# A transformer layer on eight cores: four merged first loads, a normalisation shared by three engines, and a product of two weight matrices formed ahead

## The chip, the cores and the metric

The kernel runs on 8 cores of one Trainium2 chip. No core talks to another. Each core takes a quarter of the queries of one of the two sequences, so all cores run the same program on other data. The time is the device time of the slowest core, in microseconds (us). The engines of a core are TensorE (PE), whose weight loads are listed as PEld, VectorE (DVE), ScalarE (ACT) and GpSimd (POOL); SyncE (SP) issues most of the transfers.

## What is computed

x has the shape (2, 1024, 256). A layernorm feeds a pre-norm decoder block, then come cross-attention to a context of 77 rows and a layer of decision trees, each behind a layernorm and with a residual. The part that the change touches is this:

```python
xn = _ln(x, g_attn, b_attn)                  # x is itself layernormed once before
qkv = (xn @ qkv_w + qkv_b)                   # 16 heads of 16
attn = softmax(q k^T / 4, causal) @ v
attn = attn @ out_w + out_b
x = x + attn
xs = _ln(x, g1, b1); vs = 0
for _ in range(8):                           # ctx = attn
    u = tanh(ctx @ w_ctx + xs @ w_x + b_inl)
    vs = vs + DT * (u - xs - vs); xs = xs + DT * vs
x = x + xs; x = x + ffn(_ln(x, g2, b2))      # 256 -> 1024 -> 256, gelu
# cross-attention: kh = ctx77 Wk + bk, vh = ctx77 Wv + bv, softmax, @ Wo + bo; then the trees
```

## The kernel before, in words

A core owns T = 256 queries (every fourth row of its sequence, `own_x`, two tiles of 128) and needs all 1024 rows as keys (`x_nat`, eight tiles, called pieces in pairs: tiles 0 and 1, 2 and 3, 4 and 5, 6 and 7). Every engine has a program written out by hand, and semaphores alone tie the engines to one another; there is no scheduler, so the order on an engine is the order of its code.

The start. SP issues `own_x`, pieces 0 and 2, Q's weights, and, each behind a wait, K's weights, `causal` and V's weights (L289 to L297); ACT's queue issues `ident`, `vec` and pieces 1 and 3 (L435 to L438), GpSimd's `strip` (L338). DVE forms the mean and variance of each tile (`moments`, L668), ACT the root (`deviations`, L446), DVE the reciprocal (`invert`, L673). Own rows are normalised on DVE (L684), six key tiles on ACT (`normal_keys`, L451) and the last two on DVE. TensorE turns each piece by a product with the identity (`turn_keys`, L992), ACT and DVE scale the turned halves (`scaled_keys`, L457 and L702), and TensorE forms Q (`queries_of`) and K (`keys_of`, L1004). Q and K are kept as a rounded high part and a low part. Q's first high part is made on DVE (L724), which also spreads its heads (L729). `keep_warm` (L976) runs products of a blank tile, whose results nobody reads.

The search and the attention. For each of 16 heads TensorE computes scores and DVE takes row maxima (L737, L742). Behind it runs the softmax in 32 steps of a wide and a late kind, in slots (L1150): in slot j TensorE does `scores` (L1118) for steps 2j-12 and 2j-11 and `weigh` (L1130) for the two before; ACT does the exponentials (L531), GpSimd the mask (L392), after which `weigh` may run. Slot 16 (`CONTEXT_SLOT`, the first without a head of the search) ends with `context_keys` (L1139), slot 17 with `context_values` (L1144), and ACT keeps both in slot 18 (`cross_context`, L539).

After the attention. TensorE multiplies by the output weights twice, once with queries on rows for the residual (L1183) and once with features on rows (L1189). ACT adds the output bias to the second (`ctx_own`, L573), TensorE multiplies it by w_ctx into banks 2 and 3 (L1214), and only then the eight steps begin there (L1232), on top of these sums: their `state` comes from DVE (L810), their tanh from ACT (L588, L591).

```python
            pe.wait_ge(ctx_kept, KT)
            ...
                        mm = pe.matmul(bank(2 + t)[:, m * P:(m + 1) * P], wo3[:, 1, k, m * P:(m + 1) * P],
                                       ctx_own[:, k, t * P:(t + 1) * P], start=m == 0 and k == 0,
```

Later, in the cross-attention, DVE divides each block of sums, adds the value bias (L901) and turns it (L904), three times (`cross_norm`, L882).

Of the kernel before, what the change touches and what calls it, by code (L numbers as in the profile page):

```python
# [51 lines left out]
for _name, _n in [("bq", 2), ("bk", 2), ("bv", KT * 32), ("g_attn", 2), ("b_attn", 2), ("bo", 2), ("g1", 2), ("b1", 2),  # L52
                  ("binl", 2), ("g2", 2), ("b2", 2), ("ffb1", FT), ("xbq", 2), ("xbk", 2), ("xbv", KT * 32),
                  ("parity", 2), ("hmask", 4)]:
    VEC[_name] = (sum(n for _, n in VEC.values()), _n)
# [3 lines left out]
def layer(nc, a, out_t):  # L59
    ctx = ExitStack()  # L60
    with ctx:
# [19 lines left out]
        vec = sb("vec", [P, NVEC])  # L81
        ident = sb("ident", [P, P])
# [4 lines left out]
        rows = sb("rows", [P, 3, D])  # L87
        own_x = sb("own_x", [P, NT, D])
# [12 lines left out]
        offset = sb("offset", [P, KEYS])  # L101
# [3 lines left out]
        wo3 = sb("wo3", [P, 3, KT, D])  # L105
# [23 lines left out]
        xn = sb("xn", [P, NT, D], F32, s_attn)  # L129
# [8 lines left out]
        strip = sb("strip", [P, STRIP], F32, s_attn)  # L138
# [21 lines left out]
        ctx_own = sb("ctx_own", [P, KT, T])  # L160
# [14 lines left out]
        def v_(name, i=0, n=1):  # L175
# [4 lines left out]
        own_in, xk_in, ident_in, vec_in = sem("own_in"), [sem(f"x_in{i}") for i in range(PIECES)], sem("ident_in"), sem("vec_in")  # L180
        w_in = [sem(f"w{n}_in") for n in "qkv"]
        causal_in, strip_in, rows_in, wo3_in, ctx_in, w1_in, w2_in, tree_in = [
            sem(n) for n in ("causal_in", "strip_in", "rows_in", "wo3_in", "ctx_in", "w1_in", "w2_in", "tree_in")]
# [8 lines left out]
        n1_offset, n1_done_act = sem("n1_offset"), sem("n1_done_act")  # L192
# [3 lines left out]
        q_zeroed, q_parted_dve, q_parted_pool = sem("q_zeroed"), sem("q_parted_dve"), sem("q_parted_pool")  # L196
# [7 lines left out]
        op_ps, ctx_ps, ctx_kept, c_ps, c_kept = [sem(n) for n in ("op_ps", "ctx_ps", "ctx_kept", "c_ps", "c_kept")]  # L204

        class Norm:
# [19 lines left out]
        xo_parted, xrz_ready, xo_divided, xo_shifted, xo_ready, xo_ps = [  # L226
            sem(n) for n in ("xo_parted", "xrz_ready", "xo_divided", "xo_shifted", "xo_ready", "xo_ps")]
# [46 lines left out]
        CONTEXT_SLOT = HEADS  # L274
# [694 lines left out]
        def _(pe):  # L969
# [180 lines left out]
            for j in range(SLOTS):  # L1150
# [18 lines left out]
                for s in steps:  # L1169
                    if s >= 2:  # L1170
                        weigh(s - 2)
# [320 lines left out]
```

## Time and profile before

| | |
|---|---|
| runs | 169.71, 169.71 and 169.98 us, median 169.71 |
| profiled execution | 171.59 us, its slowest core spans 169.8 us (core 5) |
| spans of the cores in it | 166.5 to 169.8 us |
| busy on core 5 | PE 154.0 us (91%), PEld 116.1 (68%), DVE 118.5 (70%), ACT 95.3 (56%), POOL 41.4 (24%) |
| chain that ended last | PE 70%, DVE 14%, ACT 6%, DMA 5%, issue 2% |
| moved | 16.50 MB |

The profiled execution's time is 1.79 us above the span of its slowest core (launch and end). A span runs from a core's first instruction to its last. The chain is followed back from the last instruction through whatever released each step. Starts below are in us from the beginning of a core's span. A 128-row fp32 product is listed as two records.

### The profile page before, as it was taken

To read this page: it belongs to the slowest core of one execution; us is meant where nothing else is said; L and a number is where in the kernel's file an instruction comes from. 1 tells how busy PE (TensorE), PEld (TensorE's weight loads), DVE (VectorE), ACT (ScalarE), POOL (GpSimd) and SP (SyncE) were. 2 spreads that over 40 slices of the span, in tenths; PEclk is the share of its full clock that TensorE was granted. 3 is DMA by queue.
4 is the path that set the end of the run, shared out by engine and by line. 5 is a ranking of instruction groups with operands and counts; after the bars stand their busy time and mean duration, and the time that the engine had idled before them with its cause. 6 is when DMAs were issued, how large, how long until landed. Compare 5 with 4: busy or idle time off the path is not lost.

```text
span 169.8 us, 3094 instructions; the slowest of 8 cores (166.5 to 169.8 us)
## 1 busy us (share of the span) xinstructions
PE 154.0 (91%) x1120; PEld 116.1 (68%) x1120; DVE 118.5 (70%) x284; ACT 95.3 (56%) x192; POOL 41.4 (24%) x69
## 2 busy tenths in 40 slices
PE   7629979999999999987999989999899989999993
PEld 2207625787767767655899956888566636999993
DVE  5757556587878894449388879986667994475672
ACT  3347364664465676855877765776534814574450
POOL 7700038583688644620000003000300000000000
PEclk9985799999999999999999999999999999999999
DMA  5846963848575500008999600000000000000001
GB/s 134 183 156 143 309 256 78 195 102 199 125 176 125 126 4 1 4 0 301 280 288 322 293 4 2 4 0 0 0 0 4 0 0 0 4 0 2 4 0 62
DMA packets 6159, 16.50 MB, mean 97 GB/s; under 512 B 1488, under 2 KB 2304, under 8 KB 5248
## 3 DMA queue, kind: packets, MB, share of 16 engines
q1 hardware_dynamic: 5472, 15.59, 32.4%
q10 hardware_dynamic: 640, 0.69, 1.5%
q8 instruction: 9, 0.15, 0.4%
q14 instruction: 6, 0.05, 0.1%
q0 software_dynamic: 32, 0.02, 0.1%
HBM read 11.26 MB, written 0.26 MB: 68 GB/s over the span
## 4 chain that ended last, share of the span: by engine, by line
PE 70%; DVE 14%; ACT 6%; DMA 5%; issue 2%; ACTq 1%; POOL 1%
PE psum L1232 9%; PE psum L1118 5%; PE psum L1069 5%; DMA x_nat<-in_x_nat 5%; PE psum L972 5%; PE psum L1130 5%; PE psum L974 4%; PE psum L973 4%; PE psum L1029 4%; PE psum L1252 4%; PE psum L1259 4%; PE psum L1012 3%; PE psum L979 3%; PE psum L999 2%; DVE st L790 2%
## 5 line engine op out<-in xcount | busy, mean ns | idle before, releaser
L737 DVE CUSTOM_DVE_ANT_0 psum<-psum,causal 128x1024 f32<-128x1024 f32 x16 | 19.9, 1245 | 3.9 <-PE psum L1069 3.9
L979 PE MATMUL psum<-blank 128*128 128x512 bf16 x72 | 20.4, 418 | 1.2 <-DVE minus L664 1.2
L531 ACT ACTIVATE prob_wide<-psum 128x1024 f32<-128x1024 f32 (+3 forms) x16 | 13.8, 865 | 8.8 <-PE psum L1118 7.7
L1232 PE MATMUL psum<-state,wx_step 128*128 128x128 f32 x128 | 16.7, 283 | 0.5 <-DVE state L826 0.3
L1232 PEld LDWEIGHTS psum<-state,wx_step 128*128 128x128 f32 x128 | 15.4, 191 | 1.7 <-DVE state L829 1.1
L742 DVE CUSTOM_DVE_ANT_0 psum<-psum,causal 128x512 f32<-128x512 f32 x16 | 11.5, 716 | 5.6 <-PE psum L1088 5.6
L442 ACT ACT_TABLE_LOAD x10 | 12.8, 1283 | 2.8 <-issue 2.6
L979 PEld LDWEIGHTS psum<-blank 128*128 128x128 bf16 x72 | 7.4, 106 | 8.7 <-issue 2.6
L1118 PEld LDWEIGHTS psum<-q,k 97*128 97x128 f32 x64 | 11.1, 188 | 3.2 <-ACT prob_wide L531 0.9
L1118 PE MATMUL psum<-q,k 97*128 97x512 f32 (+7 forms) x64 | 12.6, 319 | 0.6 <-ACT prob_wide L531 0.4
L1069 PE MATMUL psum<-k_hi,q_apart 128*128 128x512 f32 x32 | 10.9, 421 | 1.4 <-ACT k_hi L467 0.6
L392 POOL TENSOR_TENSOR prob_wide<-prob_wide,seen 128x128 int32<-128x128 int32 x16 | 7.4, 460 | 13.7 <-ACT prob_wide L531 10.4
L855 DVE TENSOR_TENSOR wt_lo<-wt,wt_hi 128x1024 fp32r<-128x1024 f32 x8 | 9.6, 1224 | 1.1 <-ACT wt_hi L608 1.0
L959 DVE SCALAR_TENSOR_TENSOR masked<-psum,silu 128x512 f32<-128x512 f32 x8 | 5.5, 692 | 6.0 <-PE psum L1375 6.0
L972 PE MATMUL psum<-wt_hi,masked_hi 128*128 128x256 f32 x32 | 9.6, 301 | 0.0
L1130 PE MATMUL psum<-prob_wide,vq 128*32 128x256 f32 (+3 forms) x128 | 8.9, 351 | 0.7 <-POOL prob_wide L392 0.7
L972 PE MATMUL psum<-h_hi,wt_hi 128*128 128x256 f32 x32 | 9.2, 287 | 0.3 <-DVE h_lo L915 0.3
L645 ACT ACTIVATE masked_hi<-masked 128x512 fp32r<-128x512 f32 x8 | 5.1, 633 | 7.8 <-PE psum L974 6.6
L973 PE MATMUL psum<-h_lo,wt_hi 128*128 128x256 f32 x32 | 8.9, 278 | 0.0
L973 PE MATMUL psum<-wt_lo,masked_hi 128*128 128x256 f32 x32 | 8.9, 278 | 0.0
L974 PE MATMUL psum<-h_hi,wt_lo 128*128 128x256 f32 x32 | 8.9, 278 | 0.0
L974 PE MATMUL psum<-wt_hi,masked_lo 128*128 128x256 f32 x32 | 8.9, 278 | 0.0
(161 smaller groups left out, 365.4 us busy)
## 6 DMA issues: line engine op xcount, KB each, us to landing
wt<-in_wt SPq DMA_DIRECT2D x4, 1024.0 KB, 16.5
k<-k_hi SPq DMA_DIRECT2D x16, 128.0 KB
w<-in_w SPq DMA_DIRECT2D x2, 1024.0 KB, 7.9
wx<-in_wx SPq DMA_DIRECT2D x1, 1024.0 KB, 9.8
q<-q_hi SPq DMA_DIRECT2D x16, 64.0 KB
k<-k_lo SPq DMA_DIRECT2D x8, 128.0 KB
wqkv<-in_wqkv SPq DMA_DIRECT2D x3, 256.0 KB, 4.0
wo<-in_wo SPq DMA_DIRECT2D x1, 768.0 KB, 8.2
```

What stands on the lines that cost most here:

```text
L442: act.activation(unused[:, column:column + 1], eps, function)
L531: act.activation(prob_of(s, q0), scores_of(s, q0), ACT.Exp, scale=SCALE).then_inc(prob_ready, 1)
L737: dve.tensor_tensor_reduce(scores, scores, causal[:], 1.0, LOW, ALU.add, ALU.max, accum_out=row_max[:, j // 4, j % 4, 1:2]).then_inc(upper ...
L742: dve.tensor_tensor_reduce(bank(lower_bank(j)), bank(lower_bank(j)), causal[:, HALF:SEQ], 1.0, LOW, ALU.add, ALU.max, accum_out=row_max[:, ...
L972: pe.matmul(out, rounded(w_hi), rounded(x_hi), start=start, stop=False, skip_group_check=True)
L973: pe.matmul(out, rounded(w_hi), rounded(x_lo), start=False, stop=False, skip_group_check=True)
L974: return pe.matmul(out, rounded(w_lo), rounded(x_hi), start=False, stop=stop, skip_group_check=True)
L979: pe.matmul(bank(at), blank[:, 0:P], blank[:], start=True, stop=True)
L1069: mm = pe.matmul(bank(6 + c), q_apart[:, m, j % HT, P:T], rounded(k_hi[:, m, c * HALF:(c + 1) * HALF]), start=True, stop=True)
L1118: mm = pe.matmul(place[:, i], k2[0:97, 2 * qd + i, kt * P:(kt + 1) * P], q2[0:97, 2 * qd + i, :, q0:T], start=s % 2 == 0 or i == 0, stop=s ...
L1130: mm = pe.matmul(psum[32 * h:32 * h + 32, 4, q0:T], vq[:, kt, 4 * qd + h], prob_of(s, q0)[:, h // 2, h % 2], start=s % KEYS == 0, stop=s % ...
L1232: mm = pe.matmul(bank(2 + t)[:, m * P:(m + 1) * P], wx_step[:, k, m * P:(m + 1) * P], state[:, n % 2, t, k], start=False, stop=m == KT - 1 ...
```

## The change

1. Loads. `own_x`, the identity, `vec` and `strip` lie side by side in one tensor `first` (774 numbers a row, 396 KB). SP issues all of the start: `first`, `x_nat` in two halves of four tiles, Q's and K's weights in one, then `causal` and V's weights, with no wait between them. ACT's queue and GpSimd's issue none of them.
2. Normalisation. Own rows and tiles 2 and 3 go to ACT, tiles 0 and 1 to GpSimd, tiles 4 to 7 to DVE. DVE waits for whole halves, and for ACT's roots in another order. ACT scales three of the four turned key halves (before two).
3. Q. `queries_of(0)` stands ahead of the keys' turning. ACT makes Q's first high part, GpSimd spreads all its heads.
4. The blank products at the start are 12, 6, 4 and 3 (before 10, 9 and 2); 3 and twice 1 are added ahead of the eight steps.
5. Joint weights. In slot 16 TensorE multiplies the transposed output weights by w_ctx (`joint_weights`) and the output bias by w_ctx (`joint_bias`); DVE keeps both (`wo_ctx`, `c_bias`). `context_keys` and what follows from it move one slot on. After the attention `context` multiplies the turned attention by `wo_ctx`, straight into banks 2 and 3; `ctx_own` and its product with w_ctx are gone.
6. The cross-attention's value bias is added once to the values, on DVE, and no more to the three blocks; `cross_context` loses its copy of the values on ACT.
7. `rows` has a fourth row (512 KB instead of 384), `wo` a fourth matrix (1024 KB instead of 768).

```diff
-            sp.dma_start(own_x[:], a["own_x"]).then_inc(own_in, 16)
-            sp.dma_start(x_nat[:, 0:2], a["x_nat"][:, 0:2]).then_inc(xk_in[0], 16)
...
+            sp.dma_start(first[:], a["first"]).then_inc(first_in, 16)
+            sp.dma_start(x_nat[:, 0:4], a["x_nat"][:, 0:4]).then_inc(x_in[0], 16)
+            sp.dma_start(x_nat[:, 4:8], a["x_nat"][:, 4:8]).then_inc(x_in[1], 16)
+            sp.dma_start(wqkv[:, 0:2], a["wqkv"][:, 0:2]).then_inc(qk_in, 16)
...
+            pool.wait_ge(n1_rs, 2)
+            for kt in range(2):
+                n = NT + kt
+                pool.tensor_scalar(x_nat[:, kt], x_nat[:, kt], mom[:, n, 0:1], rs[:, n:n + 1], ALU.subtract, ALU.mult)\
+                    .then_inc(n1_done_pool, 1)
+            pool.wait_ge(n1_done_pool, 2)
+            pool.wait_ge(q_high, 2)
+            part_queries(0)
+            part_queries(1)
...
             act.activation(sd_own[:], mom[:, 0:NT, 1], ACT.Sqrt, bias=eps).then_inc(n1_sd, 1)
+            normal(0)
+            deviations(0)
             act.wait_ge(n1_turned, 1)
...
             for k in range(KT):
                 act.activation(xn_t[:, k, 0:T], pair_of_blocks(0)[:, k], ACT.Identity, bias=v_("b_attn", k),
                                scale=v_("g_attn", k)).then_inc(xn_ready, 1)
...
+            normal(2)
+            act.wait_ge(q_ps, 1)
+            act.wait_ge(bq_set, 2)
+            keep_queries(0, rounded(q_hi), q_high)
             deviations(2)
...
+            scaled_keys(0, 0)
             deviations(3)
...
             root(n2, 0)
+            keep_context(0)
             root(n2, 1)
...
+            invert(0)
+            dve.wait_ge(x_in[0], 16)
+            statistics(0)
+            statistics(1)
+            invert(1)
+            invert(2)
+            dve.wait_ge(x_in[1], 16)
+            statistics(2)
+            statistics(3)
+            invert(3)
+            normal(2)
+            invert(4)
+            normal(3)
...
+                    dve.wait_ge(joint_ps, 1)
+                    dve.tensor_copy(wo_ctx[:], pair_of_blocks(5)).then_inc(joint_kept, 1)
+                    dve.wait_ge(joint_ps, 2)
+                    dve.tensor_tensor(c_bias[:], bank(7)[:, 0:KT], v_("binl", 0, KT), ALU.add).then_inc(joint_kept, 1)
...
-                for m in range(m0, m1):
-                    bias = v_("xbv", 32 * m, 32).rearrange("p (o c) -> p o c", o=1).to_broadcast([P, 4, 32])
-                    dve.tensor_tensor(by_query(divided[:, m, t * P:(t + 1) * P]), by_query(divided[:, m, t * P:(t + 1) * P]), bias,
-                                      ALU.add).then_inc(xo_shifted, 1)
...
+                if s == AFTER_SEARCH:
+                    pe.wait_ge(joint_kept, 2)
...
+            def joint_weights():
+
+                pe.wait_ge(wo_in, 16)
+                pe.wait_ge(lower_max, HEADS)
+                for i in range(KT):
+                    for k in range(KT):
+                        mm = pe.matmul(pair_of_blocks(5)[:, i], wo[:, 1, k, i * P:(i + 1) * P], wo[:, 2, k], start=k == 0,
+                                       stop=k == KT - 1)
+                mm.then_inc(joint_ps, 1)
+
+            def joint_bias():
+                for m in range(KT):
+                    for k in range(KT):
+                        mm = pe.matmul(bank(7)[:, m:m + 1], wo[:, 2, k, m * P:(m + 1) * P], v_("bo", k), start=k == 0,
+                                       stop=k == KT - 1)
+                mm.then_inc(joint_ps, 1)
...
             attention_out(0, 0)
             attention_out(0, 1)
-            attention_out_by_feature(0)
+            context(0, 0)
+            context(0, 1)
             attention_out(1, 0)
+            context(1, 0)
             attention_out(1, 1)
```

TensorE's order at the start. Before (blank products L979, own rows turned L989, keys turned L999, Q L1041, K L1012):

```order
L979 MATMUL psum<-blank 128x512 x10
L989 MATMUL psum<-ident,xn 128x128 x4
L979 MATMUL psum<-blank 128x512 x9
L999 MATMUL psum<-ident,x_nat 128x128 x4
L979 MATMUL psum<-blank 128x512 x2
L999 MATMUL psum<-ident,x_nat 128x128 x4
L1041 MATMUL psum<-xn_t,wqkv 128x256 x2
L999 MATMUL psum<-ident,x_nat 128x128 x8
L1012 MATMUL psum<-xn_t,wqkv 128x512 x4
```

And now (the identity lies in `first`; blank products L968, own rows turned L976, Q L1030, keys turned L988, K L1001):

```order
L968 MATMUL psum<-blank 128x512 x12
L976 MATMUL psum<-first,res 128x128 x4
L968 MATMUL psum<-blank 128x512 x6
L1030 MATMUL psum<-xn_t,wqkv 128x256 x2
L988 MATMUL psum<-first,x_nat 128x128 x4
L968 MATMUL psum<-blank 128x512 x4
L988 MATMUL psum<-first,x_nat 128x128 x4
L968 MATMUL psum<-blank 128x512 x3
L988 MATMUL psum<-first,x_nat 128x128 x8
L1001 MATMUL psum<-xn_t,wqkv 128x512 x4
```

Q moved from behind the second piece to ahead of the first one.

ACT's order in the same stretch, before (roots L448, own rows scaled L493, key tiles normalised L454, turned halves scaled L460, K's high part L467):

```order
L493 ACTIVATE xn_t<-psum,vec 128x256 x2
L448 ACTIVATE sd<-mom,small 128x2 x2
L454 ACTIVATE x_nat<-x_nat,offset,rs 128x256 x2
L448 ACTIVATE sd<-mom,small 128x2
L454 ACTIVATE x_nat<-x_nat,offset,rs 128x256 x2
L448 ACTIVATE sd<-mom,small 128x2
L454 ACTIVATE x_nat<-x_nat,offset,rs 128x256 x2
L460 ACTIVATE xn_t<-psum,vec 128x512 x2
L467 ACTIVATE k_hi<-psum,vec 128x512 x2
```

And now (roots L450, own rows normalised L459 into `res` and scaled L499, Q's high part L479, turned halves L465):

```order
L459 ACTIVATE res<-first,offset,rs 128x256 x2
L450 ACTIVATE sd<-mom,small 128x2
L499 ACTIVATE xn_t<-psum,first 128x256 x2
L450 ACTIVATE sd<-mom,small 128x2
L459 ACTIVATE x_nat<-x_nat,offset,rs 128x256 x2
L479 ACTIVATE q_hi<-psum,bq_apart,first 128x256 x2
L450 ACTIVATE sd<-mom,small 128x2
L465 ACTIVATE xn_t<-psum,first 128x512
L450 ACTIVATE sd<-mom,small 128x2
L465 ACTIVATE xn_t<-psum,first 128x512 x2
L472 ACTIVATE k_hi<-psum,first 128x512 x2
```

The roots of pieces 2 and 3 now stand behind Q's high part, and that of piece 3 behind one scaled half as well.

TensorE's order in slots 16 to 18, before (`weigh` L1130, `context_keys` L1139, `scores` L1118, `context_values` L1144):

```order
L1130 MATMUL psum<-prob_late,vq 32x64 x4
L1139 MATMUL psum<-ctx_t,wx 128x77 x4
L1118 MATMUL psum<-q,k 128x320 x2
L1118 MATMUL psum<-q,k 128x256 x2
L1130 MATMUL psum<-prob_wide,vq 32x192 x4
L1130 MATMUL psum<-prob_late,vq 32x96 x4
L1144 MATMUL psum<-wx,ctx_t 77x256 x2
L1118 MATMUL psum<-q,k 128x512 x2
```

And now (`weigh` L1119, `joint_weights` L1137, `joint_bias` L1144, `scores` L1107, `context_keys` L1128, `context_values` L1150):

```order
L1119 MATMUL psum<-prob_late,vq 32x64 x4
L1137 MATMUL psum<-wo 128x256 x4
L1144 MATMUL psum<-first,wo 128x1 x4
L1107 MATMUL psum<-q,k 128x320 x2
L1107 MATMUL psum<-q,k 128x256 x2
L1119 MATMUL psum<-prob_wide,vq 32x192 x4
L1119 MATMUL psum<-prob_late,vq 32x96 x4
L1128 MATMUL psum<-ctx_t,wx 128x77 x4
L1107 MATMUL psum<-q,k 128x512 x2
L1107 MATMUL psum<-q,k 128x64 x2
L1119 MATMUL psum<-prob_wide,vq 32x160 x4
L1150 MATMUL psum<-wx,ctx_t 77x256 x2
```

Eight products entered slot 16, and both context products moved one slot on.

## Rows read from the trace of the kernel before

**Rows 1.** Spans and mean granted clock of two of the cores

```profile
core 4: 167.9 us, clock 0.990
core 5: 169.8 us, clock 0.980
```

**Rows 2.** Timeline of core 4, start, length, what [idle before]

```profile
0.73 0.39 SPq L289 DMA_DIRECT2D own_x<-in_own_x  x1
...
4.04 0.43 DVE L669 BATCH_NORM_STATS2 stats<-own_x 128x6 f32<-128x256 f32 x1 [0.68 <-DMA own_x<-in_own_x]
...
6.87 0.63 PE L989 MATMUL psum<-ident,xn 128*128 128x128 f32 x4 [1.24 <-DVE xn L684]
...
9.23 0.43 DVE L669 BATCH_NORM_STATS2 stats<-x_nat 128x6 f32<-128x256 f32 x1 [1.37 <-DMA x_nat<-in_x_nat]
...
11.83 0.66 PE L999 MATMUL psum<-ident,x_nat 128*128 128x128 f32 x4 [2.39 <-ACT x_nat L454]
...
16.76 1.45 PE L1012 MATMUL psum<-xn_t,wqkv 128*128 128x512 f32 x3
```

**Rows 3.** Timeline of core 0, TensorE

```profile
6.88 1.09 PE L989 MATMUL psum<-ident,xn 128*128 128x128 f32 x4 [1.25 <-DVE xn L684]
7.76 3.51 PE L979 MATMUL psum<-blank 128*128 128x512 bf16 x9
...
15.29 3.60 PE L1012 MATMUL psum<-xn_t,wqkv 128*128 128x512 f32 x8
```

**Rows 4.** Windows of core 4: engines' busy us, PEclk, DMA share, GB/s last

```profile
2.00:10.50 8.50, 6.20 (x22) 2.33 (x20) 5.81 (x19) 3.23 (x8) 5.50 (x9) 1.00 0.83 205
14.00:22.00 8.00, 7.37 (x26) 4.49 (x25) 4.53 (x11) 4.16 (x8) 0.00 (x0) 0.88 0.92 288
```

**Rows 5.** Groups of core 5 by line, 0 to 45 us: busy, mean ns

```profile
L454 ACT ACTIVATE x_nat<-x_nat,offset,rs 128x256 f32<-128x256 f32 x6 | 3.3, 594 | 0.0
...
L396 POOL TENSOR_SCALAR base<-own_x,mom,rs_own 128x256 f32<-128x256 f32 x2 | 2.4, 1224 | 0.0
...
L474 ACT ACTIVATE q_hi<-psum,bq_apart,vec 128x256 fp32r<-128x256 f32 x2 | 1.0, 558 | 2.7 <-PE psum L1041 2.7
```

**Rows 6.** The chain that ended last, core 5, in order of time

```profile
34.10 1.73 PE psum L1029 x8
...
63.60 1.05 PE psum L1139 x8
64.65 0.57 PE psum L1118 x4
65.22 0.65 PE psum L1130 x16
65.87 1.03 PE psum L1144 x4
...
67.62 1.03 ACT prob_wide L531
...
69.23 0.70 PE psum L1130 x16
```

**Rows 7.** Window of core 5, slots 16 to 21, columns as in Rows 4

```profile
63.60:73.60 10.00, 9.25 (x121) 6.46 (x120) 3.88 (x13) 7.90 (x17) 5.42 (x12) 1.00 0.01 2
```

**Rows 8.** The chain again, behind the attention

```profile
80.10 1.79 PE psum L1214 x16
81.89 1.07 PE psum L1232 x8
```

**Rows 9.** Timeline of core 5, the same place

```profile
79.62 1.36 DVE L810 TENSOR_SCALAR state<-psum,g_scaled,b_scaled 128x128 f32<-128x128 f32 x4
79.66 1.28 ACT L442 ACT_TABLE_LOAD   x1
```

**Rows 10.** The chain again, cross-attention

```profile
133.64 0.51 DVE divided L901 x2
...
135.55 0.30 DVE divided L901
```

More of the change, by code:

```diff
@@ L587, in _ @@
                         for m in range(KT):
[L588 removed]
+                            ins = act.activation(drive[:, t, m], z[:, m], ACT.Tanh, bias=c_bias[:, m:m + 1])
                         ins.then_inc(u_ready, 1)
@@ L681, in invert, with statistics @@
+                if p in (0, 2):
+                    dve.scalar_tensor_tensor(offset[:, at], mom[:, at, 0], -1.0, rs[:, at], ALU.mult, ALU.mult)\
                         .then_inc(n1_offset, 1)
-            def normalize(n, x, to):
-                dve.tensor_scalar(to, x, mom[:, n, 0:1], rs[:, n:n + 1], ALU.subtract, ALU.mult).then_inc(n1_done, 1)
-            dve.wait_ge(own_in, 16)
+            def statistics(p):
+                for kt in (2 * p, 2 * p + 1):
+                    moments(NT + kt, x_nat[:, kt])
@@ L691, in _ @@
-            dve.wait_ge(n1_rs, 1)
-            for t in range(NT):
-                normalize(t, own_x[:, t], xn[:, t])
+            invert(0)
[11 more added lines that the diff above has]
+            normal(3)
+            dve.wait_ge(n1_turned, 5)
@@ L1171, in _ @@
                         weigh(s - 2)
+                if j == HEADS:
+                    joint_weights()
+                    joint_bias()
                 if j == CONTEXT_SLOT:
@@ L1208, in _ @@
                 turn_norm(n2, t, 5 - t)
[L1209 to L1217 removed]
+                keep_warm(1, 6)
             pe.wait_ge(wx_scaled, KT)
@@ L1457 @@
     shared = {
-        "vec": np.concatenate([vec[n].astype(np.float32) for n in VEC], 1),
-        "ident": np.eye(P, dtype=np.float32),
-        "rows": np.stack([np.tile(f[n][None], (P, 1)) for n in (A + "out_b", A + "ff_b2", X + "bo")], 1),
+        "rows": np.stack([np.tile(f[n][None], (P, 1)) for n in (A + "out_b", A + "ff_b2", X + "bo", X + "bv")], 1),
         "wqkv": tiles(f[A + "qkv_w"]).reshape(P, KT, 3, D).transpose(0, 2, 1, 3),
-        "wo3": np.stack([tiles(w) for w in (f[A + "out_w"][features_in_turn], f[A + "w_ctx"], f[A + "w_x"])], 1),
+        "wo": np.stack([tiles(w) for w in (f[A + "out_w"][features_in_turn], f[A + "out_w"][features_in_turn].T, f[A + "w_ctx"],
+                                           f[A + "w_x"])], 1),
         "w1": tiles(f[A + "ff_w1"]), "w2": tiles(f[A + "ff_w2"]),
@@ L1474 @@
         own = {
-            "own_x": tiles(x[j::SHARE]), "x_nat": tiles(x), "ctx_t": tiles(f["ctx_1024"][b].T),
+            "first": np.concatenate([tiles(x[j::SHARE]).reshape(P, -1), np.eye(P, dtype=np.float32),
+                                     *(vec[n].astype(np.float32) for n in VEC),
+                                     np.where(part <= SHARE * np.arange(STRIP)[None] + j, 0.0, LOW).astype(np.float32)], 1),
+            "x_nat": tiles(x), "ctx_t": tiles(f["ctx_1024"][b].T),
             "causal": hidden,
-            "strip": np.where(part <= SHARE * np.arange(STRIP)[None] + j, 0.0, LOW).astype(np.float32),
         }
```

247 lines of the change are left out of this document (98 added, 149 removed).

## The prediction

> **What bounds the kernel now.** I began with the spans of the cores. The time is that of the slowest core. The profiled execution took 171.59 us for a span of 169.8 on core 5, so 1.79 lie around the span. The median run, 169.71, then stands for a slowest span of 167.9, which is what core 4 shows here [rows 1]. So core 4 is my model of a usual run, and core 5 of an unlucky one. Next I read the page's chain: TensorE 70%, DVE 14%, and only 5% DMA, all of it x. Third came the timelines of the start. On core 4 the own rows are there at 4.04, DVE waits 1.37 us for piece 1 until 9.23, TensorE has nothing for 2.39 us before 11.83, and K's products start at 16.76 [rows 2]. Core 0 starts them at 15.29 [rows 3]. From there to the end core 4 takes 151.1 us (167.9 - 16.76), and core 0 cannot take much more, as the spans lie between 166.5 and 169.8 (page): nearly all that the start loses or wins reaches the end. Last, the chain through the slots after the search, the step into the eight iterations, and the cross-attention [rows 6, 8, 10]. In the slots TensorE is busy 9.25 of 10.00 us [rows 7]: work added to it there has 0.75 us to hide in.
>
> **The change part by part.** All starts are those of the profiled core, and the terms are differences.
>
> *Start, loads.* One queue carries everything in order. The 256 KB of own rows were usable at 4.04 [rows 2]; what stands d KB further back in the queue comes d / rate later. Over the stretch of the first loads the core moved 205 GB/s, later 288 [rows 4]; the rows are now 3 and 4 KB long instead of 2, so I take 250, between the two. `first` has 396 KB: 4.6 (4.5 to 4.7 by the two rates; 4.0 if the small transfers that used to mix in make up for it). x's halves end at 908 and 1420 KB: 6.7 and 8.8 (7.3 and 9.9 at 205, 6.4 and 8.2 at 288). Q's and K's weights end at 1932 KB: 10.9 (12.4, 10.0).
>
> *Start, engines.* From the own statistics to their turning took 2.83 us on core 4 (6.87 - 4.04) [rows 2]; ACT's two normalisations of 0.59 and an offset replace two faster ones of DVE, so 3.05, and TensorE turns own rows at 7.65. Then come two sorts of core. Core 4 turned in 0.63 us, core 0 in 1.09, and core 0 needed 3.51 us for the nine blank products behind it, up to 11.27 [rows 2, 3]: a blank product of 512 columns is 0.43 us at 1.2 GHz and 0.21 at 2.4, so core 0 was at the lower level until about 10.8, core 4 already at the higher. Core 4 fell back after its gap: its granted clock over 14 to 22 us is 0.88 [rows 4]. (Steps below that have no row of their own here, a root of 0.3 or a scaling of 0.77, are read from the view of rows 5.) On a core of the slow sort the turning ends at 8.75, and six blank products end at 11.1 (4.8 of them at 0.43 us, the rest at half of that). Only then comes Q: 1.03 us for four records of 256 columns, as L1144 takes [rows 6], to 12.1. ACT has been ready since 11.6 (own rows scaled until 9.83, the root, normalisation of two tiles until 11.6) and waits. It makes Q's high part, two of 0.56 [rows 5], to 13.15; the root of piece 2, 0.3, to 13.45. Meanwhile TensorE turns GpSimd's piece (two of 1.22 us [rows 5] from 8.9, ready at 11.4), runs four blanks and turns ACT's piece, to 14.05. ACT scales the first half, 0.77, from 13.85, and only then takes the root of piece 3, to 14.9. DVE inverts it and normalises two tiles, to 15.85, TensorE turns them, and K's products start at 16.4. On a core of the fast sort Q waits for its weights, 10.9, and the same steps give 16.2. Against core 4's 16.76 [rows 2] that is **-0.3**. Bounds: 15.3, if loads come at 288 GB/s or better on fast cores, and 17.7, if Q's weights come at 12.4; so -1.5 to +1.0. Q's high part taken from DVE saves nothing on the path, since DVE made it beside K's four products.
>
> *Slots 16 to 21.* `joint_weights` is four products of 256 columns, eight records: 0.215 us each (1.73 for eight) [rows 6], 1.73. `joint_bias` streams one column, but loads all weights: no row has one column; the nearest, 77 columns in eight records, takes 1.05 [rows 6], and I take that as its upper bound too; if the load went unseen it would be near 0.2. TensorE then waits until DVE has added the bias, about 0.27 for release and a tiny operation. `context_keys` leaves the slot (-1.05). So `scores` of slot 17 starts 1.73 + 1.05 + 0.27 - 1.05 = 2.0 late, at 66.65 instead of 64.65 [rows 6]. Then 0.57 and 0.65, `context_keys` 1.05, to 68.92; slot 18's scores 0.52 and weigh 0.63, `context_values` 1.03, to 71.10. ACT keeps them (0.54) and then the sums of the last quad (0.39), for which `weigh` of step 24 waits: 72.1 instead of 69.23 [rows 6]. Before, ACT had this behind it when the exponential at 67.62 began; now it is between two of them. Behind it the pace is the old one, TensorE and ACT by turns. **+2.9**. Bounds: +1.9, if all 0.75 us of idle time [rows 7] and part of the bias hide, and +3.4, if a product takes the 0.5 us that two of `context_values` take together with their tail.
>
> *Into the eight steps.* The 1.79 us of w_ctx products [rows 8] leave, and with them the wait for ACT's bias. What is late next is `state` of the first tile: DVE has two of the four pieces of 1.36 us at 80.3 [rows 9]; I add 0.1, because four short products (1.05) stand ahead of the second half of the output product where 1.03 stood, and one block more between its two tiles. TensorE starts at 80.4 instead of 81.89 [rows 8]. ACT's table, loaded for 1.28 us from 79.66 [rows 9], now starts behind the second `keep_context`, at 79.65, and is in before the first tanh at 81.5. **-1.4** (-1.0 to -1.6). The eight steps themselves keep their pace.
>
> *Cross-attention.* Each of the three blocks loses its addition on DVE, all on the chain: 0.51, 0.30 and again 0.30 [rows 10], and the pause behind each of about 0.02: **-1.15**. The lower bound of the gain, 0.9, is for a wait on the second tile's sums in place of one of them. The values' bias costs DVE one copy in the slots, where it is busy 3.88 of 10 us [rows 7]. The larger `wo` and `rows` are new needs only of slot 16 and later, 63 us in: 0.
>
> **The sum.** On a usual run: 169.71 - 0.3 + 2.9 - 1.4 - 1.15 = 169.76. From the profiled execution: its core 5 is 1.9 us behind core 4 by its span [rows 1], a loss of the start that the fed TensorE should not have, so 171.59 - 1.9 - 0.3 + 2.9 - 1.4 - 1.15 = 169.74. I predict **169.8**, no change that can be told: a measurement of this kernel tells 0.2%, 0.34 us, from nothing. The case's own range is 169.2 to 170.4.
>
> **Two rules of the Trainium skill.** The own rows' 256 KB took 3.3 us from issue to use (0.73 to 4.04) [rows 2]. The Trainium skill's DMA: Bandwidth & Descriptors, section "Anatomy of one DMA", gives 2.0 us plus bytes at 436 GB/s, hence 2.6 us for it. By that rule, an estimate, `first` would come at 3.7 and Q's weights at 7.3, and the sum would be that of rival A; by the rows it is mine, and the page's 2.6 against 3.3 is too short already. The other speaks against the change: GpSimd's two normalisations run while DVE forms statistics. A row has 1.22 us for one, taken while DVE searched maxima [rows 5]. The Trainium skill's GPSIMD Engine Reference, section "Key points", says that GpSimd shares its SBUF interfaces with VectorE and contends when VectorE uses two ports or two inputs; statistics read one. What it would come to here is rival D, from rows.
>
> **The rivals.**
> A. *The start pays more*, 22%: loads near 288 GB/s and TensorE at 2.4 GHz when Q comes, so that K's products start near 15.6 on every core, GpSimd's piece (11.4) being last. For it: TensorE is idle 2.39 us on core 4 and would be no more. Against it: on core 0 the clock rose late with the same blanks. -1.15 instead of -0.3: 168.9; with the best bound 168.5.
> B. *The joint products hide*, 12%: TensorE's waits and the bias give 1.0 back. For it 0.75 us of idle time; against it that the order puts them where ACT runs dry. 168.8.
> C. *Slower: Q's weights are last*, 18%. Place: `queries_of(0)` waits for 1932 KB, ACT waits behind it with the roots of pieces 2 and 3 queued behind Q's high part, DVE waits for these. Before, Q stood behind the second piece and its 256 KB came in the first load of weights. It decides as soon as the weights come after 11.1; at 205 GB/s they come at 12.4, and K's products start at 17.7. +1.0 instead of -0.3: 171.1.
> D. *Slower: GpSimd is last*, 8%: its two normalisations take 2.0 us each or more beside DVE; from 0.7 us more in all they hold TensorE's first keys, and at 4 us in place of 2.4 K's products come 0.8 us later: 170.6.
>
> **Chances.** Forecast 40%, A 22, B 12, C 18, D 8. Within the forecast 6 points fall below 169.37 and 11 above 170.05; of A and B together 32 are faster and 2 the same; C and D are slower. Faster 0.38, same 0.25, slower 0.37. The range, 168.3 to 171.3, reaches to the start's best with the rest as it is (168.55) and a little of B with it, and to rival C and a little of the joint products' worst.
>
> **What would show it.** Right: K's products at 16 to 16.6 on all cores, with less than the 3.3 us between the cores of before; TensorE with no gap above 1.3 us before them; the slots 2.9 us longer from the last head's weigh to the last; `state` to first product within 0.2 us; no addition in `cross_norm`. The forecast is wrong if K's products start before 15.7 or after 17 on the slowest core, or if the last `weigh` comes less than 2.4 us later relative to the first `context` slot. The clock can spoil it: one core that falls to 1.2 GHz in the start costs what core 5 paid.

## The result: 1.7% slower, and what the profile after shows

| | before | after |
|---|---|---|
| undisturbed executions | 169.7 to 170.5 us, median 170.0 | 172.8 to 173.7 us, median 173.3 |
| ratio | | 1.0174, 95% interval 1.0138 to 1.0209 |
| profiled execution | 171.59 us | 173.35 us, its slowest core spans 171.5 us (core 6) |
| start of K's products, by core | 15.3 to 18.7 us | 16.7 to 19.6 us |
| span less that start, by core | 151.1 to 151.5 us | 151.8 to 152.1 us |
| chain that ended last | PE 70%, DVE 14%, DMA 5% | PE 73%, DVE 11%, DMA 6% |

(In some executions the cores of a die show a lower granted clock from about 20 us on; times and spans here leave such executions or cores out, while starts of K's products, which come earlier, are read on all eight cores.)

The forecast of 169.8 us and the range up to 171.3 were both missed. The two rows on K's products say where to look. Behind them the kernel takes 0.7 us more on average, 0.4 to 0.8 by core. The rest of the loss lies ahead of them, and it differs from core to core. Some of the spans of the cores after, with the mean granted clock (the other three are 168.6 to 169.8 us):

```profile
core 0: 168.9 us, clock 0.990
core 1: 169.9 us, clock 0.990
...
core 3: 170.1 us, clock 0.980
core 4: 168.7 us, clock 1.000
...
core 6: 171.5 us, clock 0.980
```

The two cores with the lowest clock are the longest. In the other undisturbed executions the slowest core has 170.9, 171.3 and 171.6 us, so every one of them has a core like core 6. Before, the slowest core of the median run had 167.9 by the prediction's count. But among 20 later executions of the kernel before, timed beside the last experiments, it has 168.0 to 170.1, with 169.15 in the middle: slow starts are common before the change as well.

**The start.** TensorE's timeline on core 6, as in [rows 2] (own rows turned L976, blank products L968, Q L1030, keys turned L988, K L1001):

```profile
6.99 0.66 PE L976 MATMUL psum<-first,res 128*128 128x128 f32 x4 [1.42 <-ACT res L459]
7.48 1.46 PE L968 MATMUL psum<-blank 128*128 128x512 bf16 x6
12.03 2.07 PE L1030 MATMUL psum<-xn_t,wqkv 128*128 128x256 f32 x4 [3.09 <-DMA wqkv<-in_wqkv]
13.89 1.06 PE L988 MATMUL psum<-first,x_nat 128*128 128x128 f32 x4
14.74 1.91 PE L968 MATMUL psum<-blank 128*128 128x512 bf16 x4
...
19.61 1.88 PE L1001 MATMUL psum<-xn_t,wqkv 128*128 128x512 f32 x4
```

TensorE has nothing for 3.09 us and waits for Q's weights. Then four records of Q take 2.07 us. The same step on core 4:

```profile
11.61 1.13 PE L1030 MATMUL psum<-xn_t,wqkv 128*128 128x256 f32 x4 [2.09 <-DMA wqkv<-in_wqkv]
12.57 0.60 PE L988 MATMUL psum<-first,x_nat 128*128 128x128 f32 x4
...
16.78 1.45 PE L1001 MATMUL psum<-xn_t,wqkv 128*128 128x512 f32 x3
```

Here they take 1.13, and K's products start at 16.78, where they started before (16.76, [rows 2]). The windows of core 6, columns as in [rows 4], name the difference. The granted clock, third from the end, falls to the lower level (1.2 GHz, 0.50 in this column) in the gap, and stays there until 18 us:

```profile
8.00:10.00 2.00, 0.94 (x5) 0.21 (x3) 1.78 (x9) 1.15 (x4) 0.00 (x0) 1.00 0.92 251
10.00:12.00 2.00, 0.00 (x0) 0.00 (x0) 1.56 (x7) 1.32 (x4) 1.87 (x2) 0.83 1.01 309
12.00:14.00 2.00, 1.97 (x5) 1.51 (x6) 0.77 (x4) 0.00 (x0) 0.57 (x1) 0.50 1.06 337
...
16.00:18.00 2.00, 2.00 (x8) 1.32 (x7) 0.71 (x2) 0.88 (x3) 0.56 (x1) 0.50 0.98 324
```

**Behind it.** The chain of core 6 from slot 16 to the eight steps (start, length, what; `weigh` L1119, `joint_weights` L1137, `joint_bias` L1144, `scores` L1107, first step L1235):

```profile
63.91 0.63 PE psum L1119 x16
64.53 1.92 PE psum L1137 x8
66.46 0.80 PE psum L1144 x8
...
67.28 0.17 DVE c_bias L761
...
67.50 0.79 PE psum L1107 x4
...
73.25 0.70 PE psum L1119 x13
...
84.51 0.57 PE psum L1235 x3
```

From the end of slot 16's `weigh` to step 24's are 8.72 us (73.25 - 64.53) against 5.63 (69.23 - 63.60, [rows 6]): +3.09. From there to the first product of the eight steps are 11.26 (84.51 - 73.25) against 12.66 (81.89 in [rows 8], less 69.23): -1.40. In the cross-attention the blocks go straight from division to turning:

```profile
137.54 0.30 DVE divided L888
137.84 0.02 issue
137.87 0.31 DVE o_t L893
```

The additions of [rows 10] are gone. The stretch between the turned rows ahead of the cross-attention and those ahead of the trees, in the chain of core 4, first before and then after:

```profile
118.81 0.44 PE psum L1204 x2
...
138.40 0.45 PE psum L1204 x2
```

```profile
120.56 0.44 PE psum L1217 x2
...
139.12 0.45 PE psum L1217 x2
```

It takes 18.56 us against 19.59: -1.03.

### The profile page after: what moved, and what is told of

Read it like the earlier page. It is cut to its first block, busy times and chain, and to the rows that moved or that the text cites. A ratio compares the mean times of both kernels' runs of the same rounds, so it can differ in the third digit from the quotient of the medians.

```text
span 171.5 us, 3120 instructions; the slowest of 8 cores (168.6 to 171.5 us)
## 1 busy us (share of the span) xinstructions
PE 156.6 (91%) x1137; PEld 117.8 (69%) x1137; DVE 116.2 (68%) x277; ACT 94.8 (55%) x190; POOL 44.2 (26%) x72
## 4 chain that ended last, share of the span: by engine, by line
PE 73%; DVE 11%; DMA 6%; ACT 5%; issue 2%; SPq 1%; ACTq 0%; POOL 0%; DVEq 0%
PE psum L1235 9%; DMA wqkv<-in_wqkv 6%; PE psum L1107 6%; PE psum L1119 5%; PE psum L1056 5%; PE psum L961 5%; PE psum L963 4%; PE psum L962 4%; PE psum L1018 4%; PE psum L1255 4%; PE psum L1262 4%; PE psum L968 4%; PE psum L1001 3%; PE psum L1312 2%; DVE st L785 2%
## 5 line engine op out<-in xcount | busy, mean ns | idle before, releaser
L968 PE MATMUL psum<-blank 128*128 128x512 bf16 x81 | 23.6, 422 | 1.2 <-DVE minus L668 1.2
L538 ACT ACTIVATE prob_wide<-psum 128x1024 f32<-128x1024 f32 (+3 forms) x16 | 13.8, 865 | 12.1 <-PE psum L1107 11.2
L1235 PE MATMUL psum<-state,wx_step 128*128 128x128 f32 x128 | 16.7, 283 | 0.6 <-DVE state L821 0.3
L1235 PEld LDWEIGHTS psum<-state,wx_step 128*128 128x128 f32 x128 | 15.4, 191 | 2.1 <-DVE state L824 1.1
L968 PEld LDWEIGHTS psum<-blank 128*128 128x128 bf16 x81 | 8.5, 107 | 9.6 <-issue 3.4
L1107 PE MATMUL psum<-q,k 97*128 97x512 f32 (+7 forms) x64 | 12.6, 319 | 0.8 <-ACT prob_wide L538 0.4
L1107 PEld LDWEIGHTS psum<-q,k 97*128 97x128 f32 x64 | 11.1, 188 | 3.3 <-ACT prob_wide L538 0.9
L1056 PE MATMUL psum<-k_hi,q_apart 128*128 128x512 f32 x32 | 10.9, 421 | 1.4 <-ACT k_hi L472 0.6
L398 POOL TENSOR_TENSOR prob_wide<-prob_wide,seen 128x128 int32<-128x128 int32 x16 | 7.4, 461 | 16.9 <-ACT prob_wide L538 13.6
L1119 PE MATMUL psum<-prob_wide,vq 128*32 128x256 f32 (+3 forms) x128 | 8.9, 351 | 0.8 <-POOL prob_wide L398 0.4
## 6 DMA issues: line engine op xcount, KB each, us to landing
wt<-in_wt SPq DMA_DIRECT2D x4, 1024.0 KB, 16.1
```

Source lines behind the costliest of these rows:

```text
L538: act.activation(prob_of(s, q0), scores_of(s, q0), ACT.Exp, scale=SCALE).then_inc(prob_ready, 1)
L968: pe.matmul(bank(at), blank[:, 0:P], blank[:], start=True, stop=True)
L1056: mm = pe.matmul(bank(6 + c), q_apart[:, m, j % HT, P:T], rounded(k_hi[:, m, c * HALF:(c + 1) * HALF]), start=True, stop=True)
L1107: mm = pe.matmul(place[:, i], k2[0:97, 2 * qd + i, kt * P:(kt + 1) * P], q2[0:97, 2 * qd + i, :, q0:T], start=s % 2 == 0 or i == 0, stop=s ...
L1119: mm = pe.matmul(psum[32 * h:32 * h + 32, 4, q0:T], vq[:, kt, 4 * qd + h], prob_of(s, q0)[:, h // 2, h % 2], start=s % KEYS == 0, stop=s % ...
L1235: mm = pe.matmul(bank(2 + t)[:, m * P:(m + 1) * P], wx_step[:, k, m * P:(m + 1) * P], state[:, n % 2, t, k], start=False, stop=m == KT - 1 ...
```

## The experiments

Two theories of the start. **C**: TensorE runs dry before Q's weights, its clock falls on some cores, and the slowest core pays for that. **W**: what costs is that Q's weights come last and ACT holds back what DVE waits for; the clock only goes with it. The runs show in the end that W sets the base of all cores and C the slowest one. "Mean span" is over the cores of all executions of a kernel; it was 167.8 us for the kernel before (167.9 beside the last runs) and 169.6 after. "K starts" are those of the one profiled execution of a kernel (before: mean 16.2, from 15.3 to 18.7; after: mean 17.6, from 16.7 to 19.6).

**The later parts alone** (rest_alone). The kernel before with points 5 to 7 of the change and the blank products ahead of the eight steps; its `xn` shares the space of `res4`, for room.

> The kernel before with the parts behind the start alone: joint weights and bias, the context product with them, the moved context products and the value bias added once. Loads, normalisation, Q and the blank products of the start stay as before. Theory S (the start is what costs): on core 4 everything behind K's products took 0.72 us more after the change than before (turned rows ahead of the trees at 139.12 against 138.40), so this kernel comes at 170.0 + 0.7 = 170.7 us, and K's products start on its cores where they did before, 15.3 to 18.7. Theory R (the rest costs more than core 4 shows, because the later parts collide on some cores): 172 us or more.

Measured: ratio 1.0034 (0.9998 to 1.0070), median 171.2 against 170.5 us, mean span 168.0. Span less K's start is 151.7 to 152.0, as in the changed kernel. So this part costs 0.2 us (by the mean span) to 0.7 (by the medians), and theory S holds. The start of the change costs the rest: 2.3 to 2.8 of the 3.0 us by which the ratio of the change puts the slowest core, and 1.6 us on the average core (169.6 less 168.0).

**More blank products** (warm16):

```diff
-            keep_warm(6, 5)
+            keep_warm(16, 5)
             queries_of(0)
```

> The changed kernel with 16 blank products between the turning of the own rows and Q in place of 6. Theory C (TensorE has nothing for 2 to 3 us before Q's weights arrive, the clock falls to 1.2 GHz on some cores, and the slowest core pays for it): the ten more take 2.1 us at 2.4 GHz and fill the gap, so that the cores that fell start K's products at 16.8 to 17.2 instead of 17.9 to 19.6; cores that were at 1.2 GHz there already (0 and 3) pay up to 1.7 us and start at 18.5 or so. The slowest span falls from 171.5 to about 170.5, the time to about 172.3. Theory W (Q's weights and the order behind them cost, the clock is a side effect): no change on any core that waited for the weights, time 173.3 us.

Measured: none of its eight times can be used, but the start of each core can: the granted clock is 1.00 up to 20 us on all eight, and the 16 blank products take 3.62 us on each. TensorE on core 6:

```profile
7.83 3.62 PE L968 MATMUL psum<-blank 128*128 128x512 bf16 x16
12.17 1.13 PE L1030 MATMUL psum<-xn_t,wqkv 128*128 128x256 f32 x4 [0.73 <-DMA wqkv<-in_wqkv]
...
17.34 1.88 PE L1001 MATMUL psum<-xn_t,wqkv 128*128 128x512 f32 x4
```

Q takes 1.13 us on every core, and K's products start at 16.8 to 17.9, with no core near 19.6. The clock is what the slowest core paid, up to 2.3 us (19.6 against 17.3 on core 6). But no core starts before 16.8 either, the mean start falls only from 17.6 to 17.3, and the mean span is 169.6 as before the edit: theory W's part is untouched.

**No blank products** (no_warm), the reverse: the 6, 4 and 3 are gone.

> The changed kernel without the 13 blank products that stand between the turning of the own rows and K's products. Theory C (the clock is what the slowest core of the changed kernel pays): now TensorE idles 3 us or more ahead of Q on every core, most cores fall to 1.2 GHz, and K's products start at 18 to 19.7 on most of them, not on one in eight; the median of the cores' spans rises from 169.5 to 170.5 or more. Theory W (only the arrival of Q's weights counts): K's products start where they did on each core, or up to 0.3 us earlier, since the blanks are gone.

Measured: all eight cores wait 2.6 to 4.7 us for Q's weights, and all eight form Q in 2.07 us or 2.08. Core 4, timeline and windows:

```profile
11.81 2.07 PE L1030 MATMUL psum<-xn_t,wqkv 128*128 128x256 f32 x4 [4.06 <-DMA wqkv<-in_wqkv]
...
17.89 1.45 PE L1001 MATMUL psum<-xn_t,wqkv 128*128 128x512 f32 x3
```

```profile
10.00:12.00 2.00, 0.19 (x1) 0.19 (x2) 1.88 (x7) 0.90 (x2) 1.64 (x2) 0.50 1.06 331
12.00:14.00 2.00, 2.00 (x6) 1.53 (x7) 0.18 (x1) 0.07 (x1) 0.00 (x0) 0.50 1.01 327
```

K's products start at 17.5 to 19.0, mean 18.3; mean span 170.6, and the two times are 173.6 and 174.3 us. Theory C gets its yes: the fall is now on every core. The latest start is earlier than on core 6 of the changed kernel (19.0 against 19.6), where seven blank products at half speed stand between the turnings; that these are the reason was not tested. The core gains nothing by it: on four cores the lower level lasts into K's products, their span less K's start is 152.8 to 153.3 us, and the slowest core has 172.3.

**Q's products later** (q_behind): `queries_of(0)` behind the second piece, and on ACT both roots and a scaled half ahead of Q's high part.

> The changed kernel with Q's products behind the turning of the second piece again, and on ACT the roots of pieces 2 and 3 and the first scaled half ahead of Q's high part. Loads stay merged. Theory C: TensorE now waits for GpSimd's piece (11.4 to 12.6) where it waited for Q's weights (11.2 to 12.0), so the gap and the fall of the clock stay; DVE gets its roots at 13.1 instead of 14.0 at the latest, K's products start 0.7 us earlier on the cores at 2.4 GHz and as late as 18 to 19 on one that fell: 172.5 to 173.3 us. Theory W: what stands behind Q's weights is free, K's products start at 15.6 to 16.2 on all cores, and the time is 170.5 to 171.5 us.

Measured: ratio 1.0139 (1.0087 to 1.0192), median 173.5 us, mean span 169.6, K starts 16.0 to 19.5, mean 17.5. The earliest cores gained 0.7 us, as theory C said, and the mean and the tail next to nothing. TensorE now waits for GpSimd's piece instead, 2.2 to 3.2 us on six cores; seven of the eight show a granted clock below 1.00 somewhere in the start. So the place of Q in TensorE's order is not the cause by itself: a gap as long stays without it.

**Q's weights earlier** (q_first):

```diff
-            sp.dma_start(x_nat[:, 4:8], a["x_nat"][:, 4:8]).then_inc(x_in[1], 16)
-            sp.dma_start(wqkv[:, 0:2], a["wqkv"][:, 0:2]).then_inc(qk_in, 16)
+            sp.dma_start(wqkv[:, 0], a["wqkv"][:, 0]).then_inc(qk_in, 16)
+            sp.dma_start(x_nat[:, 4:8], a["x_nat"][:, 4:8]).then_inc(x_in[1], 16)
+            sp.dma_start(wqkv[:, 1], a["wqkv"][:, 1]).then_inc(k_in, 16)
```

> The changed kernel with Q's weights loaded alone, ahead of the second half of x, and K's weights behind it. They come some 256 + 396 + 512 KB into the queue, at 8 to 8.6 us instead of 11.2 to 12.0. Theory C: Q's products follow at once on the own rows scaled at 9.4 to 10, no gap above 1 us, no core falls to 1.2 GHz before K's products, these start at 16 to 17 on all cores, and the time is 170.5 to 171.2 us. Theory W says the same of the cores at 2.4 GHz but expects the second half of x, 1 us later at 10, to take its place: DVE's statistics of it end at 13.5 instead of 12.7, K's products at 16.7 as before: 172.5 us or more.

Measured: only one of its six times can be used, 172.35 us; mean span 169.0, K starts 16.5 to 17.8, mean 17.0. The gap ahead of Q is under 1 us on every core. What is last instead, on core 0 (roots L451, inverses L682, DVE's normalisations L695):

```profile
9.87 1.10 PE L1032 MATMUL psum<-xn_t,wqkv 128*128 128x256 f32 x4 [0.79 <-ACT xn_t L500]
12.31 0.66 PE L989 MATMUL psum<-first,x_nat 128*128 128x128 f32 x4 [1.33 <-POOL x_nat L371]
...
14.76 0.28 ACT L451 ACTIVATE sd<-mom,small 128x2 f32<-128x2 f32 x1
...
15.07 0.17 DVE L682 RECIPROCAL rs<-sd 128x2 f32<-128x2 f32 x1 [1.08 <-ACT sd L451]
```

DVE has its last statistics at 12.88, not at 13.5 as theory W expected of the later half of x, but the root it needs stands on ACT behind a scaled half that waits for the turned pieces. Both theories missed here: the time is 1.1 us above C's range, and K's products start near W's 16.7, but not because of the later half of x.

**The root, too** (q_first_roots): in q_first, `deviations(3)` right behind `deviations(2)`.

> Q's weights loaded alone ahead of the second half of x, as in q_first, and ACT's root of piece 3 directly behind that of piece 2, ahead of the first scaled half. Theory O (the order on ACT holds DVE): in q_first DVE waited 1.08 us for this root (inverse at 15.07, statistics done at 12.88); now the root is there at 13.2, DVE's four normalisations end at 14.7 instead of 16.0, and K's products start at 15.2 to 15.5 on a core at 2.4 GHz instead of 16.5: the mean span falls by 1.1 us against q_first. Rival: GpSimd's piece (12.3) with the blanks and the scalings behind it holds the first half until 15.7, and only 0.5 us is gained.

Measured: ratio 1.0021 (0.9991 to 1.0052), mean span 168.1, K starts 15.1 to 17.0, mean 15.9. On core 0:

```profile
12.48 0.29 ACT L451 ACTIVATE sd<-mom,small 128x2 f32<-128x2 f32 x1 [0.23 <-DVE mom L676]
...
13.54 0.15 DVE L682 RECIPROCAL rs<-sd 128x2 f32<-128x2 f32 x1
...
15.27 1.02 PE L1003 MATMUL psum<-xn_t,wqkv 128*128 128x512 f32 x2
```

K's start is inside theory O's 15.2 to 15.5, and the mean span falls by 0.9 us against q_first, where O said 1.1. Two moved orders take the changed kernel's loss in the start away whole: the mean span is that of rest_alone within 0.2 us. Merged transfers and three engines at the normalisation cost nothing by themselves, and gain nothing; the order of the queue and of ACT cost. The clock still falls for about 3 us on three cores, core 6, the last to start K's products (16.96), among them.

**The root alone** (roots_only), the same edit with the weights left last.

> The changed kernel with one edit: ACT's root of piece 3 directly behind that of piece 2, ahead of the first scaled half. Q's weights stay behind the second half of x. Theory O with C: on cores that keep 2.4 GHz K's products start 0.6 us earlier (16.1 to 16.3 instead of 16.7 to 17.0), on cores that fell while waiting for Q's weights the turning at 1.2 GHz is last and nothing or 0.3 us is gained: slowest cores still at 171, time 172.8 to 173.2 us. If the order on ACT were the whole loss, the time would be near 171.5 us.

Measured: ratio 1.0107 (1.0065 to 1.0150), median 172.6 us, slowest cores at 170.7 in the middle; K starts 16.1 to 18.5, mean 17.1, in two groups: 16.1 to 16.9 on five cores, 17.7 to 18.5 on three. The first group gained 0.6, the tail stayed, as expected, but not in one way: on core 0 the clock had fallen when Q began (1.96 us), on core 2 it fell about 1.4 us behind Q's start, and core 3 formed Q at 2.4 GHz but had its weights only at 12.52. Either order alone brings the mean start from 17.6 to 17.0 or 17.1, both together to 15.9.

**The value bias alone** (cross_only): point 6 on the kernel before.

> The kernel before with one part of the change: the value bias of the cross-attention added once to the values on DVE, and no more to the three blocks; ACT's copy of the values goes. Trace of the change: 1.03 us less between the turned rows ahead of the cross-attention and those ahead of the trees (20.33 to 19.30... by 118.81 to 139.12 before against 120.56 to 139.86 expected here). Expected on every theory: 1.0 us less than before. If the addition of 0.5 us on DVE in the slots is not hidden, 0.5 us less of that.

(The bracket in it mixes two ends; the stretch is the 19.59 and 18.56 us above.) Measured: ratio 0.9937 (0.9906 to 0.9969), mean span 166.5; span less K's start 150.0 to 150.2, 1.1 less than before on average. A gain that the addition in the slots does not eat.

**The joint products out of the slots** (joint_late): rest_alone, with `joint_weights` in two halves around the last two `weigh`, kept by ACT.

```diff
-                if j == HEADS:
-                    joint_weights()
-                    joint_bias()
...
+            joint_weights(0)
             weigh(STEPS - 2)
             weigh(STEPS - 1)
+            pe.wait_ge(prob_ready, STEPS)
+            joint_weights(1)
...
             attention_out(1, 0)
+            context(0, 0)
             attention_out(1, 1)
+            context(0, 1)
+            context(1, 0)
+            context(1, 1)
+            joint_bias()
```

> The start of before with the changed later parts, but the joint products moved out of slot 16: the first half of joint_weights stands ahead of the last two weigh, the second behind them, joint_bias behind the context products, and ACT keeps all of them in place of DVE; context_keys and context_values are back in slots 16 and 17. Theory J (in the slots every product added costs its full time, while behind the last scores TensorE waits for ACT, GpSimd and DVE anyway): the last weigh comes 3.1 us earlier than with the joint products in the slots, the first product of the eight steps 2.5 to 3 us earlier, and nothing behind is later. Against the joint parts in slot 16 with the same start that is 171.2 - 2.7 = 168.5 us, about 1.5 us under the kernel before of the same chip. Theory K (the step into the eight steps is bound by TensorE's own products): the 1.7 us of weights and 0.8 of bias only move, the first product comes where it did in the kernel before (7.8 us behind the last weigh's end), and the gain against before is that of the cross-attention alone, 1.0 us.

Measured: ratio 0.9912 (0.9875 to 0.9949), median 168.9 us, mean span 165.9, 2.1 under rest_alone. Span less K's start is 149.8 to 150.1. The chain of core 4 (joint weights L1146, attention products L1202, context L1208, bias L1153, table L442, tanh L591):

```profile
68.88 0.67 PE psum L1131 x16
69.55 1.06 PE psum L1146 x4
70.61 0.63 PE psum L1131 x16
71.24 1.06 PE psum L1146 x4
72.30 1.29 PE psum L1202 x6
73.59 0.44 PE psum L1208 x4
...
75.81 0.80 PE psum L1153 x8
...
78.30 1.28 ACT L442
...
79.80 0.53 ACT drive L591 x2
```

Theory J has the slots right: from the end of slot 16's `weigh` to step 24's core 4 takes 5.53 us, against 5.62 before. Of the 2.7 us it promised 2.0 came. The second half of the weights holds up the attention products, which DVE waits for, and ACT's table now comes late for the first tanh. So theory K has a part in it, too: against before the joint weights gain 0.2 us, the value bias 1.1.

**The bias earlier** (joint_late2): `joint_bias` directly behind the last attention product, `c_bias` ahead of the second root.

> joint_late with joint_bias directly behind the last attention product, and ACT's c_bias ahead of the second root. In joint_late ACT had its table loaded from 78.30 (on a core whose last weigh ended at 71.24), and the first tanh at 79.70 waited for it although the product was done at 79.4. Theory: keep_context begins at 76.7 instead of 77.14, the table is in at 79.1, the first product starts at 78.0 instead of 78.35: 0.3 to 0.5 us less, 168.5 us. Rival: the state of the first tile on DVE is last by then, and nothing is gained: 168.9 us.

Measured: ratio 0.9897 (0.9862 to 0.9933), mean span 165.9, span less K's start 149.7 to 149.9, 0.1 less than joint_late. The rival was right that nothing is gained: the table is in time, and the first product waits for the state. The chain of core 4 shows what the state itself waits for (blank products L980, own rows turned L1230, first step L1248), and the timeline when DVE had the rows normalised:

```profile
75.57 0.65 PE psum L980 x3
76.22 0.22 PE psum L1230 x2
...
77.31 1.14 PE psum L1248 x8
```

```profile
74.75 0.41 DVE L805 TENSOR_SCALAR xh<-res,mv,rs 128x256 f32<-128x256 f32 x1
```

The rows are ready at 75.16, the last `context` product ends at 75.57, and three of the change's own blank products hold the turning until 76.22. In the changed kernel they fill a wait (the turning comes 0.78 us behind them on core 6); here they stand in the chain, on all eight cores and in the next run too. By these rows they cost up to 0.65 us, an estimate: no run leaves them out.

**Everything that worked** (both): the start of q_first_roots and the later parts of joint_late2.

> The start of q_first_roots (merged first loads, normalisation shared by three engines, Q's weights ahead of the second half of x, roots ahead of the scalings) with the later parts of joint_late2. The mean span of the cores was 168.1 with that start and joint products in slot 16, 168.0 with the start of before and the same rest. If the parts add up, this is within 0.2 us of joint_late2 in the mean span, 166.0, and its time at 168.4 to 169.0 us. If the merged start spares the cores the fall of the clock, the slowest core is 0.3 us closer to the mean than with the start of before.

Measured: ratio 0.9892 (0.9835 to 0.9949), median 169.1 us, mean span 166.2, span less K's start 149.6 to 150.0, K starts 15.2 to 17.6. The parts add up, and the kernel is 1.1% faster than before. But joint_late2, with the start of before, is 1.0% faster already: the merged start adds nothing that can be told. That it spares the slowest core anything is not shown either: its middle value is 167.4 us, that of joint_late2 167.3.

## Why the prediction was wrong

- **The start, -0.3 with +1.0 at the worst: +2.7 on the core that sets the time** (K's products at 19.0 to 19.7 on the slowest, its spans of 170.9 to 171.6 less 151.9, against 16.8); the mean start moved by +1.4 (16.2 to 17.6). Three steps failed. First, Q's weights: 250 GB/s gave 10.9 us; they came at 11.2 to 12.0, so rival C's condition (after 11.1) was met on every core. Between `first` (4.49) and the weights (11.61) core 4 got 1536 KB (of 1024 bytes) in 7.12 us, 221 GB/s, nearer the slower of [rows 4]. Second, and this is the larger one, the gap ahead of Q had no price in clock. The working itself has the gap: on a fast core the own rows' turning from 7.65 and six blank products end at about 9.6, Q waits to 10.9, and I had read on core 4 of before what a gap of 2.39 us does [rows 2, 4]. Yet I let Q and the turnings run at the higher level, and I took core 5's 1.9 us for a loss "that the fed TensorE should not have". The last sentence of the prediction names a core that falls as what could spoil it, but no term and no rival had a price for it. TensorE was fed less: 1.8 to 3.1 us with nothing ahead of Q on six cores, three of which (1, 5 and 6) fell to 1.2 GHz. Cores 0 and 3 had fallen already ahead of the own rows, in waits of 2.33 and 2.84 us; core 3, with hardly a gap ahead of Q, formed it in 2.07 us and started K's products at 18.03. Third, I took core 4 for the usual slowest core; but eight cores draw a start each, and the time is the worst of the eight draws. That holds for the kernel before, too: against its later executions (169.15 in the middle) the slowest core lost 2.2 us in all, against the 167.9 of the prediction 3.5. On core 4 itself the term missed by little: +0.02 measured for -0.3, though the prediction's own steps (16.2 and 16.4 against 16.76) gave -0.4 to -0.6. (The spread of the starts before was 3.4 us, from 15.27 to 18.70, not 3.3.)
- **Slots, +2.9: +3.09.** `joint_weights` 1.92 (1.73), `joint_bias` 0.80 (1.05), the wait for DVE's bias 0.24 (0.27), and the `scores` behind it 0.79 in place of 0.57, since their weights are loaded only behind the wait, at 67.49 (before at 64.42, while `context_keys` still ran). Inside its bounds. Rival B (the joint products hide) is out.
- **Into the eight steps, -1.4: -1.40.** Right, for the reason given.
- **Cross-attention, -1.15: -1.03.** Right, one tenth too much. Another 0.07 is lost between the two.
- **The rest together: +0.35 forecast, +0.73 measured**, of which rest_alone confirms 0.2 to 0.7. With the start that is 3.4 us, against 3.3 between the medians (173.3 and 170.0) and 3.0 by the ratio.
- **Rival A** (the start pays more) is out with its loading rate. A rule of the Trainium skill stood behind it: 2.0 us plus bytes at 436 GB/s (DMA: Bandwidth & Descriptors, section "Anatomy of one DMA"), a fit for single transfers issued by GpSimd. Carried over to these, which SyncE issues one behind the other, it would put the weights at 7.3, an estimate; they landed at 11.2 to 12.0. The trace decides against it here.
- **Rival C** had place and sign, and named what queues behind ACT: q_first_roots, which moves the weights and one of the two roots forward, takes the start's loss away. Its price, +1.0, lacked the clock.
- **Rival D** is out: GpSimd took 2.44 us for two normalisations while DVE formed statistics (10.13 on core 6), 1.22 for one as in [rows 5]. The Trainium skill's contention rule (GPSIMD Engine Reference, section "Key points") names two-input and two-port operations of VectorE, and statistics, with one input, slowed nothing here.

## What to carry to other kernels

When a change lets an engine wait for a later transfer, price the wait twice: the time itself, and what the clock of TensorE is worth behind it, on the worst of the cores and not on a typical one. Merging transfers is free only if what is needed first also stands first in the merged queue; a root in the wrong place on ACT cost as much as the transfer did (each order alone gave back 0.5 to 0.6 us of the mean start, both 1.7). And work that is to be hidden belongs where the chain runs through other engines: the joint products lengthened the slots, where TensorE was busy 93% of the time [rows 7], by 3.1 us, and cost 2.0 us less around the last `weigh`. And where an order changes, look again at the blank products behind it: they may no longer fill a wait.

## What the runs showed that I had not expected

- The fall of the clock is not set by the length of the gap alone: core 2 of the changed kernel waited 2.91 us ahead of Q and kept its granted clock at 1.00, core 1 waited 2.49 and formed Q in 1.96 us instead of 1.13. Which core falls was not settled.
- The column of the granted clock shows 1.00 until the first change that the trace has, even where products run at the lower level: core 4 of the changed kernel takes 5.30 us for its first 12 blank products under 1.00, and 1.46 for the next six. At the beginning of a span the lengths are the surer sign.
- A product of one column that loads 128 of weights took 0.10 us a record (0.80 for eight), against 0.13 for 77 columns: most of the price does not go with the columns.
- Blank products guard the clock where they fill the gap (warm16: 1.00 on all cores) and cost about double where the clock has fallen: four took 1.91 us on core 6 and 1.03 on core 4.
